# A vision tower on eight cores: mixing per pair, steps closer together, a new order of the last pairs, and filler matmuls behind the last group's steps

## The chip, the cores and the metric

The kernel runs on the 8 cores of one Trainium2 chip. The batch has 64 images and each core finishes 8 of them; the cores exchange nothing. The metric is the device time of the slowest core in microseconds. TensorE (PE) does the matrix products, VectorE (DVE) element-wise work and scans, ScalarE (ACT) functions and copies, GpSimd (POOL) small jobs, and SyncE (SP) issues the loads.

## The reference

Each of 64 patches of an image has its own three weight matrices of 768 x 192:

```python
q = jnp.einsum('bnf,nfd->bnd', flat, Wq) + bq      # k and v alike
scores = jnp.einsum('bnd,cnd->nbc', q, k) / jnp.sqrt(jnp.float32(ATT))
attn = jnp.einsum('nbc,cnd->bnd', jax.nn.softmax(scores, axis=-1), v)
ln = (attn - mu) / jnp.sqrt(var + EPS) * ln_g + ln_b
att = ln + flat @ p1_w + p1_b
h = att @ w0 + b0          # then w1, w2, w3, w4: no function between them
proj = h + att @ p2_w + p2_b
return jax.nn.softmax(proj, axis=2)
```

Attention goes over the 64 images of the batch, patch by patch, so every core needs k and v of all 64 images, and q of its own 8. A class token is set ahead of the 64 tokens. Then comes a scan over the tokens with 16 states for each of 192 channels, around a residual connection:

```python
delta = softplus(x @ Wd.T + bd); Bt = x @ WB.T; Ct = x @ WC.T
h = exp(-delta * lam) * h + delta * Bt;  y = h * Ct;  out = y.reshape(192 * 16) @ Wout.T + bout
```

and last a layer norm, a rounding to int8, a product with an int8 matrix and a second residual connection.

## The kernel before

**Folding.** Since w0 to w4 have no function between them, PE first multiplies them into one matrix (step `fold`: `w3t` by `w4`, `w2t` by that, `w1t`, `w0t`, and `p1t`). The matrices lie in memory that is used for other things later: `w3t`, `w4` and `w0t` in the third slot of `ring`, `w2t` in `work`, `w1t` in `wout`.

**Pairs.** The 64 patches go by in 32 pairs. `ring` holds the weights of three pairs (`RING`); those of one pair come in four loads, two for k and q together (`in_wkq`, 1152 KB each) and two for v (`in_wv`, 576 KB each). The images (`in_x`) come for two pairs at a time. SP issues all loads in one queue, and waits before a load until PE is done with the memory (`kq_done`, `v_done`). Step `kq` makes k for 64 and q for 8 images in bank `ps_kq`; ACT copies it; `turn` transposes; DVE adds biases; `score` multiplies, DVE and ACT do the softmax; `place` turns it and ACT copies it to `probT`; `v` makes the values in `ps_v`, which ACT copies to `v_sb`. All products are fp32; each of them shows as two records in the trace.

**Groups.** After 8 pairs a group has 16 tokens x 8 images = 128 rows. Step `mix` multiplies `probT` by `v_sb` into `ps_mix`. There are four such groups and a small one of the class token. The steps of a group then follow in a fixed order: `center`, `attn_turn`, `project` and `soften` (layer norm, product with the folded matrix, softmax, layer norm: the result is `xs`), `token_turn`, `step_size` (products for delta, B and C), `split`, `stack`. Then come batches of state tiles. A group has 24 tiles of 128 rows (8 channels x 16 states). For each batch, `spread` copies delta to 128 rows by a product with a 0/1 matrix, `decay` is the input product on DVE (L961) and the exponential on ACT (L767), `scan` is L969, `read` multiplies the state by C (L979), and `output` multiplies by `wout` into `ps_o`. A batch may have 4 tiles (512 columns), since 512 columns fill a PSUM bank. Last are `quantise`, `quant_turn`, `ffn`, `finish`, `store`.

**Order.** `schedule()` writes one list of steps, and every engine goes through it and does its share of each. `group_hooks()` cuts a group's steps into hooks, and between the parts of the pairs one hook is put in. An empty hook (`wait`) leaves a gap. So the steps of groups 1 to 3 lie between the pairs of the next group; those of the last group have nothing beside them. In its last batches all but DVE wait for DVE.

In step `split` delta is in fp32, but the 0/1 product takes bf16. So DVE cuts delta into three bf16 parts, and ACT and DVE bring them to `d_stack` by nine copies (step `stack`).

Of the kernel before, what the change touches and what calls it, by code (L numbers as in the profile page):

```python
# [12 lines left out]
ALU = mybir.AluOpType  # L13
# [10 lines left out]
KT = 6  # L24
# [19 lines left out]
CLASS_AT = 3  # L44
SCAN_LAG = 2
SCAN_TILES = BANK // (max(GROUP_PAIRS) * 2 * OWN)
assert sum(GROUP_PAIRS) == NPAIR and max(GROUP_PAIRS) * 2 * OWN <= 128 and not any(n % 2 for n in GROUP_PAIRS)


class Group:  # L50


    def __init__(self, index, first_pair, pairs, first_token, batches_before):
# [4 lines left out]
        starts = [0, *range(SCAN_TILES // 2, NT, SCAN_TILES), NT]  # L58
# [23 lines left out]
def group_hooks(g):  # L82

    wait = [[]]
    hooks = []
    if g.np:
        hooks += [["center"]] + 2 * wait + [["attn_turn"], ["project", "soften", "step_bias"]] + 2 * wait
    else:
        hooks += [["soften", "step_bias"]] + wait
    hooks += [["token_turn"], ["step_size", "split"]] + wait + [["stack"]]  # L90
    for i in range(g.nb + SCAN_LAG + 2):
        step = [("spread", i), ("scan", i - SCAN_LAG), ("decay", i), ("read", i - SCAN_LAG), ("output", i - SCAN_LAG - 2)]
        hooks.append([(name, j) for name, j in step if 0 <= j < g.nb])
    hooks += [["quantise"]] + 3 * wait + [["quant_turn"], ["ffn", "finish"], ["store"]]
    return [[(s if isinstance(s, tuple) else (s, 0)) + (g,) for s in hook] for hook in hooks]


def schedule():
# [3 lines left out]
    for n in range(NPAIR + 1):  # L102
        if n == CLASS_AT:
            waiting += group_hooks(GROUPS[0])
        for part in range(3):
            if n < NPAIR:
                order.append(("kq", part, n))
# [4 lines left out]
            if part == 2 and n - 1 in ends:  # L112
                order.append(("mix", 0, ends[n - 1]))
            if part == 2 and n < NPAIR:
                order.append(("copy_kq", 0, n))
                if n + 1 in ends:
                    order.append(("copy_own", 0, ends[n + 1]))
            if waiting and n < NPAIR:
                order += waiting.pop(0)
        for part in range(3):  # L120
            if n:
                order.append(("v", part, n - 1))
            if part == 0 and n < NPAIR:
# [3 lines left out]
            if part == 1 and n < NPAIR:  # L127
                order.append(("score", 0, n))
            if part == 2 and n - 1 in ends:
                order.append(("mix", 1, ends[n - 1]))  # L130
                if n < NPAIR:
                    waiting += group_hooks(ends[n - 1])
            if waiting and n < NPAIR:
                order += waiting.pop(0)
    for hook in waiting + group_hooks(GROUPS[-1]):
        order += hook
# [19 lines left out]
def vit_tower(nc, a, out):  # L156
    with ExitStack() as ctx:
# [31 lines left out]
        identb = sb("identb", [128, 128], BF16)  # L189

        stack_spread = sb("stack_spread", [DH, QUAD // CT, 128], BF16)
# [28 lines left out]
        d_part = sb("d_part", [DH, 3, 2 * MMAX], BF16)  # L220
        d_stack = sb("d_stack", [DH, 3 * 2 * MMAX], BF16)
        b_rep = sb("b_rep", [128, MMAX])
# [32 lines left out]
        def packed(t, table, name):  # L255
# [19 lines left out]
        ps_w = [psum(f"ps_w{i}") for i in range(3)]  # L275
        OWN_COLS = slice(BANK - D, BANK)
        C_AT = BANK - D
# [7 lines left out]
        w3_loaded = [sem(f"w3_loaded{i}") for i in range(2)]  # L285
# [22 lines left out]
        delta_ready, part0_ready, rest_ready, part1_ready, parts_ready = (  # L308
            sem(s) for s in ("delta_ready", "part0_ready", "rest_ready", "part1_ready", "parts_ready"))
        stacked, part_sum, joined = (sem(s) for s in ("stacked", "part_sum", "joined"))  # L310
# [5 lines left out]
        on_grid = sem("on_grid")  # L316
# [22 lines left out]
        def _(sp):  # L339
            sp.dma_start(w4, a["w4"]).then_inc(w4_loaded, 16)  # L340
            for i in range(2):
                cols = slice(i * KT // 2 * 128, (i + 1) * KT // 2 * 128)
                sp.dma_start(w3t[:, :, cols], a["w3t"][:, :, cols]).then_inc(w3_loaded[i], 16)
            for dst, src in small:
                sp.dma_start(dst, src).then_inc(small_loaded, 16)  # L345
# [4 lines left out]
            for n in range(NPAIR + 1):  # L350
                if n < NPAIR and n % 2 == 0:
                    i = n // 2
                    slot = 2 * (i % XRING)
                    if i >= XRING:
# [3 lines left out]
                                 a["x"][i]).then_inc(x_loaded[i % XRING], 16)  # L358
                if n == RING - 1:
# [3 lines left out]
                if n < NPAIR:  # L363
                    if n >= RING:
                        sp.wait_ge(kq_done, n - RING + 1)
                    for i in range(2):
                        at = ((n % RING) * 3 + i) * PIECE
                        sp.dma_start(ring[:, at:at + PIECE], a["wkq"][n, i]).then_inc(kq_loaded[n % RING][i], 16)  # L368
                if n:
                    if n > RING:  # L370
                        sp.wait_ge(v_done, n - RING)
                    at = ((n - 1) % RING * 3 + 2) * PIECE
                    for i in range(2):
                        sp.dma_start(ring[:, at + i * PIECE // 2:at + (i + 1) * PIECE // 2],  # L374
                                     a["wv"][n - 1, i]).then_inc(v_loaded[(n - 1) % RING][i], 16)
# [8 lines left out]
        def _(pe):  # L384
            def mm(o, l, r, start, stop):
                return nc.tensor.matmul(o, l, r, start=start, stop=stop, skip_group_check=True)  # L386

            def fold(f, wt, m, wt_loaded):

                for i in range(KT):  # L390
                    b = f * KT + i
                    if i * len(wt_loaded) % KT == 0:
# [781 lines left out]
```

## Time and profile before

| | |
|---|---|
| median of 3 runs | 483.36 us (480.03 to 483.62) |
| profiled execution, its own time | 481.98 us |
| span of its slowest core (5) | 480.1 us |
| spans of the 8 cores | 476.7 to 480.1 us |
| PE, DVE, ACT busy | 82%, 30%, 22% of the span |
| read from HBM | 138.12 MB |

The span goes from a core's first to its last instruction; the profiled execution took 1.9 us more than the span of its slowest core. All rows further down are of core 5. Times in them are microseconds from the start of the span.

### The profile page before, as it was taken

To read this page: it belongs to the slowest core of one execution; us is meant where nothing else is said; L and a number is where in the kernel's file an instruction comes from. 1 tells how busy PE (TensorE), PEld (TensorE's weight loads), DVE (VectorE), ACT (ScalarE), POOL (GpSimd) and SP (SyncE) were. 2 spreads that over 40 slices of the span, in tenths; PEclk is the share of its full clock that TensorE was granted. 3 is DMA by queue.
4 is the path that set the end of the run, shared out by engine and by line. 5 is a ranking of instruction groups with operands and counts; after the bars stand their busy time and mean duration, and the time that the engine had idled before them with its cause. 6 is when DMAs were issued, how large, how long until landed. Compare 5 with 4: busy or idle time off the path is not lost.

```text
span 480.1 us, 10924 instructions; the slowest of 8 cores (476.7 to 480.1 us)
## 1 busy us (share of the span) xinstructions
PE 391.5 (82%) x4520; PEld 293.1 (61%) x4520; DVE 142.2 (30%) x383; ACT 104.9 (22%) x356; POOL 26.0 (5%) x94
## 2 busy tenths in 40 slices
PE   0699999798875979997759699997596999968473
PEld 0699977575644656865546477775454777745462
DVE  3000011132200318920102159311012594102395
ACT  1011111143110126311101164111011540201450
POOL 0000010000100010000000200000002000000100
PEclk9899999799987989998969789999697899969578
DMA  6999999999999999999999999999999999970000
GB/s 196 264 317 335 316 328 324 331 335 321 331 336 330 331 333 331 336 329 319 336 329 331 334 334 324 341 330 317 339 342 331 325 336 321 333 240 4 1 1 8
DMA packets 25030, 139.22 MB, mean 290 GB/s; under 512 B 2883, under 2 KB 5718, under 8 KB 16406
## 3 DMA queue, kind: packets, MB, share of 16 engines
q1 hardware_dynamic: 24390, 138.13, 87.6%
q8 instruction: 37, 0.61, 0.5%
q10 hardware_dynamic: 592, 0.40, 0.3%
q14 instruction: 11, 0.09, 0.1%
HBM read 138.12 MB, written 0.40 MB: 288 GB/s over the span
## 4 chain that ended last, share of the span: by engine, by line
PE 38%; DMA 29%; SPq 22%; DVE 4%; ACT 3%; issue 3%; POOL 1%; POOLq 0%; ACTq 0%; DVEq 0%
DMA ring<-in_wkq 27%; PE ps_w L386 13%; PE ps_kq L386 10%; SPq L368 8%; PE ps_o L386 7%; SPq L374 6%; PE ps_v L386 5%; SPq L357 4%; SPq L380 3%; DMA bffn_bc<-in_bffn 3%; ACT d_stack L757 2%; PE ps_att L386 1%; DVE work L979 1%; DVE work L969 1%; SPq L345 1%
## 5 line engine op out<-in xcount | busy, mean ns | idle before, releaser
L386 PE MATMUL ps_kq<-ring,xring 128*8 128x96 f32 (+1 forms) x2304 | 132.7, 307 | 49.4 <-DMA ring<-in_wkq 49.1
L386 PEld LDWEIGHTS ps_kq<-ring,xring 128*8 128x8 f32 (+1 forms) x2304 | 96.8, 117 | 72.5 <-issue 65.0
L386 PE MATMUL ps_v<-ring,xring 128*64 128x192 f32 x768 | 84.9, 344 | 0.0
L873 DVE TENSOR_TENSOR kT_sb<-ps_att,p 96x256 f32<-96x256 f32 x32 | 13.4, 420 | 179.9 <-PE ps_att L490 179.9
L386 PEld LDWEIGHTS ps_v<-ring,xring 128*64 128x64 f32 x768 | 47.5, 139 | 20.8 <-issue 13.3
L386 PE MATMUL ps_o<-wout,work 128*128 128x192 f32 (+1 forms) x240 | 42.2, 340 | 3.5 <-DVE work L979 3.5
L767 ACT ACTIVATE work<-ps_w,neglam 128x128 f32<-128x128 f32 (+1 forms) x120 | 32.5, 349 | 30.0 <-DVE work L961 29.9
L386 PEld LDWEIGHTS ps_o<-wout,work 128*128 128x128 f32 (+1 forms) x240 | 32.4, 173 | 7.4 <-DVE work L979 4.8
L969 DVE TENSOR_TENSOR_SCAN work<-work 128x544 f32<-128x544 f32 (+3 forms) x35 | 32.9, 939 | 0.0
L719 ACT ACTIVATE probT<-ps_att 128x16 f32<-128x16 f32 x32 | 5.9, 186 | 116.9 <-PE ps_att L386 116.9
L386 PE MATMUL ps_w<-ring 128*128 128x192 f32 x72 | 15.3, 382 | 15.9 <-DMA ring<-in_w3t 11.6
L979 DVE TENSOR_TENSOR work<-work,ps_mix 128x512 f32<-128x512 f32 (+3 forms) x35 | 27.7, 791 | 0.3
L708 ACT ACTIVATE prob<-ps_att,smax 40x64 f32<-40x64 f32 x32 | 9.9, 309 | 75.0 <-DVE smax L884 74.7
L386 PEld LDWEIGHTS ps_w<-ring 128*128 128x128 f32 x72 | 14.7, 232 | 16.1 <-issue 16.1
L697 ACT ACTIVATE kq_sb<-ps_kq 128x288 f32<-128x288 f32 x32 | 13.2, 413 | 42.3 <-PE ps_kq L386 42.3
L961 DVE TENSOR_TENSOR work<-ps_w,b_rep 128x512 f32<-128x512 f32 (+3 forms) x35 | 18.0, 515 | 11.0 <-PE ps_w L386 10.6
L1077 POOL COPY xown<-xring 128x96 f32<-128x96 f32 x32 | 8.3, 289 | 216.7 <-DMA xring<-in_x 151.1
L386 PE MATMUL ps_w<-d_stack,stack_spread 96*128 96x128 bf16 (+1 forms) x120 | 12.6, 226 | 6.8 <-ACT d_stack L757 5.8
L490 PE MATMUL ps_att<-ident,kq_sb 128*96 128x128 f32 x96 | 17.2, 289 | 0.5 <-ACT kq_sb L697 0.5
L386 PEld LDWEIGHTS ps_w<-d_stack,stack_spread 96*128 96x128 bf16 x120 | 7.9, 105 | 12.1 <-issue 11.4
L490 PEld LDWEIGHTS ps_att<-ident,kq_sb 128*96 128x96 f32 x96 | 9.1, 128 | 9.8 <-issue 6.0
L386 PEld LDWEIGHTS ps_att<-pick,prob 40*64 40x64 f32 x128 | 7.0, 149 | 12.5 <-issue 9.9
(145 smaller groups left out, 326.7 us busy)
## 6 DMA issues: line engine op xcount, KB each, us to landing
ring<-in_wkq SPq DMA_DIRECT2D x64, 1152.0 KB, 27.5
ring<-in_wv SPq DMA_DIRECT2D x64, 576.0 KB, 27.7
xring<-in_x SPq DMA_DIRECT2D x16, 768.0 KB, 28.4
ring<-in_w3t SPq DMA_DIRECT2D x2, 1152.0 KB, 11.8
work<-in_w2t SPq DMA_DIRECT2D x1, 2304.0 KB, 18.1
wout<-in_w1t SPq DMA_DIRECT2D x1, 2304.0 KB, 24.1
wout<-in_wout SPq DMA_DIRECT2D x1, 2304.0 KB, 14.4
ring<-in_w SPq DMA_DIRECT2D x1, 576.0 KB, 4.8
```

The lines of the kernel that those rows point to most:

```text
L357: sp.dma_start(xring[:, slot:slot + 2, :, :, :].rearrange("p n k e c -> p (n k e c)"), a["x"][i]).then_inc(x_loaded[i % XRING], 16)
L368: sp.dma_start(ring[:, at:at + PIECE], a["wkq"][n, i]).then_inc(kq_loaded[n % RING][i], 16)
L374: sp.dma_start(ring[:, at + i * PIECE // 2:at + (i + 1) * PIECE // 2], a["wv"][n - 1, i]).then_inc(v_loaded[(n - 1) % RING][i], 16)
L380: sp.dma_start(bv_ring[0:g.M, g.g % 2, :], a["bv"][OWN * (g.t0 - 1):OWN * (g.t0 - 1) + g.M, :]).then_inc(bv_loaded[g.g % 2], 16)
L386: return nc.tensor.matmul(o, l, r, start=start, stop=stop, skip_group_check=True)
L490: last = nc.tensor.transpose(ps_att[0:DH, i * 128:(i + 1) * 128], kq_sb[:, i * DH:(i + 1) * DH], ident[:, :])
L697: fn(kq_sb[:, :], ps_kq[:, 0:D + DH], ACT.Copy).wait_op(kq_done, n + 1, "sem-ge").then_inc(kq_copied, 1)
L767: last = fn(segments(a_buf, g, j, j + 1)[:, :, 1:], ps_w[i % 3][:, (j - j0) * g.M:(j - j0 + 1) * g.M].rearrange("p (b t) -> p b t", t=g.T) ...
L873: v.tensor_tensor(kT_sb[:, :, :, :].rearrange("p h e c -> p (h e) c"), ps_att[0:DH, 0:256].rearrange("p (i c) -> p i c", c=NB), bk[:, n, : ...
L961: v.tensor_tensor(in_tiles(segments(db_buf, g, j0, j1)[:, :, 1:]), rep, b, ALU.mult).wait_op(rep_ps, g.b0 + i + 1, "sem-ge").then_inc(inpu ...
L969: v.tensor_tensor_scan(h_buf[:, j0 * w:j1 * w], a_buf[:, j0 * w:j1 * w], db_buf[:, j0 * w:j1 * w], 0.0, ALU.mult, ALU.add).wait_op(decay_r ...
L979: v.tensor_tensor(y_buf[:, j0 * g.M:j1 * g.M].rearrange("p (j t b) -> p j b t", t=g.T, b=OWN), in_tiles(segments(h_buf, g, j0, j1)[:, :, 1 ...
```

## The change

1. **First loads.** The eight small loads move from SP's queue to ACT's. `w3t` is loaded in three parts by rows of the product (6 KB in a row for a partition) and no longer in two by columns (1.5 KB), and `first_fold` accumulates all six outputs at once as the parts land. The k and q weights of pair 2 are issued after the first fold, no longer after the third.
2. **Mixing.** `mix` is done pair by pair. Before, three quadrants of a group were mixed in one step and the last in another.
3. **Hooks.** `group_hooks` has fewer empty hooks, `OUTPUT_LAG` is 1 where it was 2, and the batches are 2, 2, 4, 4, 4, 4, 2, 2 tiles (before 2, 4, 4, 4, 4, 4, 2).
4. **Delta.** `spread` is an fp32 product that reads `delta` itself. The parts, `stack` and its nine copies are gone. Delta is worked out in two halves in two banks, and B and C are both copied to SBUF (`bc_rep`); before, C was read from PSUM.
5. **Reading order.** `read` writes `y_buf` in the order in which it reads (image, token); before, it wrote it in the order (token, image), with a step of 8 elements. A permuted identity (`by_row`) brings the residual to the same order, and the store turns it back.
6. **Last pairs.** SP issues the values of pair 30 ahead of k and q of pair 31. On PE the values of pair 30 come ahead of k and q of pair 31, whose q products are split in two halves.
7. **Filler.** In the last group `keep_busy` puts bf16 products of 512 columns that nobody reads behind PE's steps.

```diff
-CLASS_AT = 3
+CLASS_AT = 4
+BUSY_BEHIND = {"mix": 2, "attn_turn": 2, "project": 11, "token_turn": 3, "step_size": 1, "spread": 1, "output": 11, "quant_turn": 2}
+OUTPUT_LAG = 1
...
-        starts = [0, *range(SCAN_TILES // 2, NT, SCAN_TILES), NT]
+        starts = [0, SCAN_TILES // 2, *range(SCAN_TILES, NT, SCAN_TILES), NT - SCAN_TILES // 2, NT]
...
-            for dst, src in small:
-                sp.dma_start(dst, src).then_inc(small_loaded, 16)
...
+                if n == NPAIR - 1:
+                    load_values(n - 1)
+                if n < NPAIR:
+                    if n == RING - 1:
+                        sp.wait_ge(fold_ps, KT)
...
+            def keep_busy(count):
+
+                for _ in range(count):
+                    mm(ps_kq[:, :].rearrange("p (i c) -> p i c", c=128), identb[:, :],
+                       identb[:, :].unsqueeze(1).to_broadcast([128, BANK // 128, 128]), True, True)
...
+            def mix(n):
...
+                pe.wait_ge(placed, n + 1)
+                last = mm(ps_mix[QUAD * q:QUAD * (q + 1), 0:D + 1], probT[:, 2 * q + side, :], v_sb[:, 2 * q + side, :], False,
+                          side == 1).wait_op(v_copied, n + 1, "sem-ge")
...
-                    last = mm(ps_w[i % 3][:, cols], stack_spread[:, q, :], d_stack[:, at:at + g.M], True, True)
+                    last = mm(ps_w[i % 3][:, cols], spread[rows, q, :], delta[rows, h * g.M:(h + 1) * g.M], True, True)
...
+            for dst, src in small:
+                act.dma_start(dst, src).then_inc(small_loaded, 16)
...
-                v.tensor_tensor(y_buf[:, j0 * g.M:j1 * g.M].rearrange("p (j t b) -> p j b t", t=g.T, b=OWN),
+                v.tensor_tensor(y_buf[:, j0 * g.M:j1 * g.M].rearrange("p (j b t) -> p j b t", t=g.T, b=OWN),
```

The list of a core's PE work from the values of pair 30 to the last mixing, before. `ps_v` is the values (4 or 12 products), `ps_kq` k (64x192) and q (8x96), `ps_att` the transposes, scores and placing:

```order
L386 MATMUL ps_kq<-ring,xring 64x192 x12
L386 MATMUL ps_att<-pick,prob 64x16 x2
L386 MATMUL ps_kq<-ring,xring 8x96 x24
L386 MATMUL ps_v<-ring,xring 64x192 x4
L490 MATMUL ps_att<-ident,kq_sb 96x128 x3
L386 MATMUL ps_v<-ring,xring 64x192 x4
L386 MATMUL ps_att<-kT_sb,qT_sb 8x64 x4
L386 MATMUL ps_v<-ring,xring 64x192 x4
L386 MATMUL ps_att<-pick,prob 64x16 x2
L386 MATMUL ps_mix<-v_sb,probT 32x193 x6
L386 MATMUL ps_v<-ring,xring 64x192 x12
L386 MATMUL ps_mix<-v_sb,probT 32x193 x2
```

The same place on PE in the changed kernel, from the second half of k of pair 31 on:

```order
L417 MATMUL ps_kq<-ring,xring 64x192 x6
L417 MATMUL ps_kq<-ring,xring 8x96 x12
L417 MATMUL ps_v<-ring,xring 64x192 x6
L537 MATMUL ps_att<-ident,kq_sb 96x128 x3
L417 MATMUL ps_v<-ring,xring 64x192 x2
L417 MATMUL ps_att<-kT_sb,qT_sb 8x64 x4
L417 MATMUL ps_v<-ring,xring 64x192 x4
L417 MATMUL ps_att<-pick,prob 64x16 x2
L417 MATMUL ps_mix<-v_sb,probT 32x193
L417 MATMUL ps_kq<-identb 128x512 x2
L591 MATMUL ps_w<-ident,attn 96x128 x2
```

The 12 value products of pair 30 and six of the mixing products are no longer behind the last k weights, and half of the q products of pair 31 have moved ahead of them.

DVE in the last group from delta to the second read, before:

```order
L926 SCALAR_TENSOR_TENSOR delta<-ps_w,dexp 96x256
L931 CAST d_part<-delta 96x256
L932 TENSOR_TENSOR delta<-delta,d_part 96x256
L934 CAST d_part<-delta 96x256
L935 TENSOR_TENSOR d_part<-delta,d_part 96x256
L941 COPY d_stack<-d_part 32x256 x3
L961 TENSOR_TENSOR work<-ps_w,b_rep 128x16x16
L961 TENSOR_TENSOR work<-ps_w,b_rep 128x32x16
L969 SCALAR_TENSOR_TENSOR work<-work 128x272
L961 TENSOR_TENSOR work<-ps_w,b_rep 128x32x16
L979 TENSOR_TENSOR work<-work,ps_mix 128x2x8x16
```

and in the changed kernel:

```order
L980 SCALAR_TENSOR_TENSOR delta<-ps_w,dexp 96x128
L980 SCALAR_TENSOR_TENSOR delta<-ps_o,dexp 96x128
L997 TENSOR_TENSOR work<-ps_w,bc_rep 128x16x16 x2
L1005 SCALAR_TENSOR_TENSOR work<-work 128x272
L997 TENSOR_TENSOR work<-ps_w,bc_rep 128x32x16
L1013 TENSOR_TENSOR work<-work,bc_rep 128x256
L1005 SCALAR_TENSOR_TENSOR work<-work 128x272
```

Seven DVE instructions between delta and the first input product are gone, and the scan is given a second small batch.

## Rows read from the trace of the kernel before

**Rows 1.** Page, part 2: 40 slices of 12 us

```profile
DMA  6999999999999999999999999999999999970000
GB/s 196 264 317 335 316 328 324 331 335 321 331 336 330 331 333 331 336 329 319 336 329 331 334 334 324 341 330 317 339 342 331 325 336 321 333 240 4 1 1 8
```

**Rows 2.** Windows: busy us of PE, PEld, DVE, ACT, POOL, PEclk, DMA share, GB/s

```profile
2.00:11.00 9.00, 0.00 (x0) 0.00 (x0) 4.09 (x19) 0.35 (x1) 0.00 (x0) 1.00 0.81 222
...
15.00:18.00 3.00, 2.22 (x14) 1.92 (x12) 0.00 (x0) 0.00 (x0) 0.00 (x0) 1.00 0.93 107
...
100.00:400.00 300.00, 253.38 (x3179) 181.79 (x3176) 98.57 (x261) 72.18 (x252) 17.28 (x57) 0.90 1.00 331
...
424.00:433.00 9.00, 7.13 (x80) 5.12 (x82) 0.00 (x0) 0.51 (x2) 0.00 (x0) 0.51 0.53 189
```

**Rows 3.** Chain that ended last, from 400 us: start, us, what

```profile
401.97 25.95 DMA ring<-in_wkq
...
440.86 0.43 DVE attn L895
...
443.19 0.43 DVE e_sb L907
...
446.17 0.56 DVE xs L821
...
455.50 0.42 DVE work L961
...
471.12 2.23 PE ps_o L386 x12
...
477.74 0.36 DVE o_sb L1007
```

**Rows 4.** Timeline of the last pairs; then issue and landing of pair 31's values

```profile
412.81 1.15 PE L386 MATMUL ps_kq<-ring,xring 128*64 128x192 f32 x12
...
428.05 2.19 PE L386 MATMUL ps_kq<-ring,xring 128*64 128x192 f32 x12 [1.42 <-DMA ring<-in_wkq]
...
430.50 2.11 PE L386 MATMUL ps_kq<-ring,xring 128*8 128x96 f32 x48
...
413.07 0.81 SPq L374 DMA_DIRECT2D ring<-in_wv  x2
...
DMA to landing us min/median/max: 19.1/19.6/20.1
```

**Rows 5.** Timeline from the turned tokens to delta, last group

```profile
446.77 0.66 PE L547 MATMUL ps_w<-ident,xs 128*96 128x128 f32 x2 [3.02 <-DVE xs L821]
...
447.47 0.38 ACT L734 ACTIVATE xsT<-ps_w 96x256 f32<-96x256 f32 x1 [2.90 <-PE ps_w L547]
447.90 2.15 PE L386 MATMUL ps_w<-xsT,p 96*96 96x128 f32 x8 [0.47 <-ACT xsT L734]
...
451.27 0.26 ACT L747 ACTIVATE b_rep<-ps_w 128x128 f32<-128x128 f32 x1
451.40 0.42 DVE L926 SCALAR_TENSOR_TENSOR delta<-ps_w,dexp 96x256 f32<-96x256 f32 x1 [4.16 <-ACT dexp L744]
```

**Rows 6.** Groups by form, 440 to 480 us (busy, mean ns), and one output batch

```profile
L969 DVE TENSOR_TENSOR_SCAN work<-work 128x544 f32<-128x544 f32 x5 | 6.3, 1258 | 0.0
L979 DVE TENSOR_TENSOR work<-work,ps_mix 128x512 f32<-128x512 f32 x5 | 5.3, 1067 | 0.0
L961 DVE TENSOR_TENSOR work<-ps_w,b_rep 128x512 f32<-128x512 f32 x5 | 3.3, 667 | 0.0
...
468.91 1.57 PE L386 MATMUL ps_o<-wout,work 128*128 128x192 f32 x8 [0.83 <-DVE work L979]
```

**Rows 7.** Windows of the last group: PEclk is the third number from the end

```profile
440.00:444.00 4.00, 2.77 (x14) 1.39 (x12) 1.73 (x5) 0.81 (x3) 0.74 (x2) 1.00 0.00 0
444.00:447.00 3.00, 0.23 (x1) 0.24 (x2) 1.34 (x5) 0.55 (x2) 1.93 (x6) 0.61 0.00 0
...
461.00:473.00 12.00, 8.52 (x45) 7.39 (x46) 11.19 (x14) 3.22 (x12) 0.00 (x0) 0.97 0.00 1
```

More of the change, by code:

```diff
@@ L86, in group_hooks @@
     if g.np:
-        hooks += [["center"]] + 2 * wait + [["attn_turn"], ["project", "soften", "step_bias"]] + 2 * wait
+        hooks += [["center"]] + 0 * wait + [["attn_turn"], ["project", "soften", "step_bias"]] + 1 * wait
     else:
         hooks += [["soften", "step_bias"]] + wait
-    hooks += [["token_turn"], ["step_size", "split"]] + wait + [["stack"]]
-    for i in range(g.nb + SCAN_LAG + 2):
-        step = [("spread", i), ("scan", i - SCAN_LAG), ("decay", i), ("read", i - SCAN_LAG), ("output", i - SCAN_LAG - 2)]
+    hooks += [["token_turn"], ["step_size", "split"]] + 1 * wait
+    for i in range(g.nb + SCAN_LAG + OUTPUT_LAG):
+        step = [("spread", i), ("scan", i - SCAN_LAG), ("decay", i), ("read", i - SCAN_LAG),
+                ("output", i - SCAN_LAG - OUTPUT_LAG)]
         hooks.append([(name, j) for name, j in step if 0 <= j < g.nb])
-    hooks += [["quantise"]] + 3 * wait + [["quant_turn"], ["ffn", "finish"], ["store"]]
+        hooks += 0 * wait if g is not GROUPS[-1] else []
+    hooks += [["quantise"]] + 2 * wait + [["quant_turn"], ["ffn", "finish"], ["store"]]
     return [[(s if isinstance(s, tuple) else (s, 0)) + (g,) for s in hook] for hook in hooks]
@@ L101, in schedule, with hook @@
     ends = {g.last: g for g in GROUPS if g.np}
-    for n in range(NPAIR + 1):
+    final = NPAIR - 1
+    def hook():
+        if waiting:
+            order.extend(waiting.pop(0))
+    for n in range(final):
         if n == CLASS_AT:
@@ L126, in schedule @@
                 order.append(("copy_v", 0, n - 1))
-            if part == 1 and n < NPAIR:
+            if part == 1:
                 order.append(("score", 0, n))
             if part == 2 and n - 1 in ends:
[L130 to L136, printed above, removed]
+                order.append(("mix", 0, n - 1))
+                waiting += group_hooks(ends[n - 1])
+            hook()
+    last = ends[final]
+    for part in range(3):
+        order.append(("v", part, final - 1))
+        if part == 1:
+            order.append(("place", 0, final - 1))
+            order.append(("mix", 0, final - 2))
+        hook()
+    order.append(("copy_v", 0, final - 1))
+    order.append(("kq", 0, final))
+    hook()
+    order.append(("mix", 0, final - 1))
+    order.append(("kq", 1, final))
+    order.append(("copy_kq", 0, final))
+    order.append(("v", 0, final))
+    order.append(("turn", 0, final))
+    order.append(("v", 1, final))
+    order.append(("score", 0, final))
+    order.append(("v", 2, final))
+    order.append(("copy_v", 0, final))
+    order.append(("place", 0, final))
+    order.append(("mix", 0, final))
+    for steps in waiting + group_hooks(last):
+        order += steps
     return order
@@ L454, in kq @@
                         pe.wait_ge(kq_copied, n)
+                chunks = range(part * KT // 2, (part + 1) * KT // 2) if n == NPAIR - 1 else range(KT) if part == 2 else ()
                 if part < 2:
@@ L460, in kq @@
                                k == 0, k == KT - 1)
-                else:
-                    for k in range(KT):
+                if chunks:
+                    for k in chunks:
                         x = xring[:, n % (2 * XRING), k, :, :]
```

246 lines of the change are left out of this document (117 added, 129 removed).

## The prediction

> **What bounds the kernel now.** I read the 40 slices first, then windows, then the chain that ended last, then its end in order of time. The slices [rows 1] cut the run into three. From slice 2 to slice 35 the DMA engines are 90% busy or more and move some 330 GB/s. In the middle the share is 1.00 at 331 GB/s, while PE is busy 253.4 of 300 us [rows 2]. So the middle is a stream of weights, and nothing that engines do there moves the end as long as they keep up. PE has 15% to spare. Two stretches are left: the start, where the stream isn't yet full, and the end, after it. The chain [rows 3] says where the stream stops counting: the second half of the k and q weights of pair 31 lands at 427.9 (401.97 + 25.95). From there to the end of the span, 52 us, no load matters but the last values.
>
> The chain's end has five stretches: 427.9 to 440.86 the last pairs, to 446.73 normalising up to `xs`, to 455.50 step sizes and stacking, to 473.35 the batches, to 478.10 quantising and the output. The store and what lies around the span (481.98 - 478.10 = 3.9 us) stay.
>
> **1. First loads.** From 2 to 11 us the engines move 222 GB/s at a share of 0.81, from 15 to 18 us 107 GB/s at 0.93 [rows 2]. Against 331 GB/s the first stretch loses 9 x 109 / 331 = 3.0 us, of which 9 x 0.19 = 1.7 us is idle engines. The second loses 3 x 224 / 331 = 2.0 us; there the engines are busy, so it is small packets. Moving the small loads to ACT's queue lets SP issue its large ones earlier, which fills idle time, and `w3t` in rows of 6 KB makes fewer packets. The small packets stay as they are. Lower bound of the gain: nothing, if the start is bound by something else. Upper bound: 3.0 us, or 5.0 if the small packets vanished in idle time. I take 1.8, near the idle time, since that is what an earlier issue can fill. The Trainium skill ("DMA: Bandwidth & Descriptors", section "Issuing engines are not separate DMA queues") says that loads issued by several engines run on the same 16 DMA engines and that this saves only the issuing time. By it the 2.0 us of small packets would stay in full, which no row here can show by itself.
>
> PE ends its folding earlier, but what is gained there is only waited out: pair 3's weights come by the stream. SP's new place for pair 2's weights can't starve the stream, since it takes a wait away. The stream's end moves by 1.8 us and no more.
>
> **2. The middle.** fp32 `spread` products cost PE more. Eight fp32 records of 96 to 128 columns took 2.15 us at half clock [rows 5], so some 1.1 at full clock for the four tiles of a batch; the bf16 ones can't be dearer than that, nor below nothing. For 24 tiles that is at most 6 x 1.1 = 6.6 us per group, where a group has 94 us of stream (8 pairs of 3.9 MB at 331 GB/s), of which PE has 15% or 14 us to spare. Mixing per pair is the same count of products. Closer hooks make PE wait at most for the softening, some 3.5 us a group. The two make 10 us a group, less than the 14. The stream hides them, so they are worth 0; without that cover the three groups that lie beside pairs would cost up to 30 us.
>
> **3. Last pairs.** Now after 427.9: k (12 records, 2.19), q (48 records, 2.11), values of pair 30 with turn and score, mixing, values of pair 31, mixing: 13.0 us, half of it at half clock, since the same 12 records take 1.15 at full clock [rows 4]. In the new order what follows the landing L of pair 31's second half is k 2.2, q 24 records 1.05, half the values 2.2 (at half clock), turn 0.6, bias 0.6, score 0.4, maximum and exponential 0.8, placing and its copy 0.5, mixing 0.4: some 8.8 us. But L is later: the values of pair 30 (1.15 MB) are now ahead of it. At 331 GB/s that is 3.5 us; yet the stream's end is the same, 433 us (413.07 + 20.1, [rows 4]), and the last windows carry only 189 GB/s at a share of 0.53 [rows 2], which says that most engines are done and a few late ones end it. I take 2.4 us: L = 430.3. Then mixing ends at 439.1 in place of 440.9: a gain of 1.8. Bounds: 0.5 if L = 431.4 and 0.2 is lost in the waits, 4.2 if L didn't move at all.
>
> **4. Normalising.** The same chain of instructions on DVE, ACT and POOL. On PE there are now fillers: 2 behind mixing, 2 behind the first turn, 11 behind the projection. No row shows a bf16 record of 512 columns. Bounds: above, 12 records of 192 columns take 1.15 us at full clock [rows 4], so 0.5 ns a column and 0.26 us for 512; below, nothing. Eleven are then at most 2.8 us, plus 0.6 of bias products queued behind them. The window is from 443.19 to 446.73, 3.5 us [rows 3]. They fit, by 0.1 us at the upper bound. At half clock they take 5.4 and `token_turn`, queued behind them, is 2.5 us late. What the fillers are to give is the clock: PE was idle from 444 until 446.77 and its granted clock fell (0.61 in that window, [rows 7]). With fillers that idle time is under a microsecond, so I take the clock as full (2.4 GHz) from there on. Stretch: 0.
>
> **5. Step sizes.** Now 446.73 to 455.50: 8.8 us. New, at full clock: turn 0.4 (now 0.66), copy 0.4, fillers 3 x 0.25 beside that copy, so 0.3 late, first half of the delta products 0.55 (half of 8 records of 2.15, at twice the clock). ACT: three functions of 128 columns, each 0.3 (between the 0.26 of 128 columns and the 0.38 of 256, [rows 5]), 0.9. PE meanwhile does the second half and B and C (12 records, 1.6), so ACT's copy of B and C starts some 2.5 us after `xs` is turned and takes 0.4; then the second half's three functions 0.9 and its delta 0.3, which DVE has ahead of its first input product. Sum: 0.9 + 2.5 + 0.4 + 0.9 + 0.3 + 0.2 between = 5.2. Gain 3.6. Bounds: 2.5 with all of PE's part at half clock, 4.2 without the fillers' part. The nine copies and four splits are off the path altogether; PE's `spread` 0 (4 records, 0.5, after 2.5 + 0.25) is ready before DVE is.
>
> **6. Batches.** Now 455.50 to 473.35 = 17.85 us, with DVE busy 11.19 of 12 us in 461 to 473 [rows 7]: DVE is the bound. A batch of 4 tiles is scan 1.26, input 0.67, read 1.07 [rows 6]. Input and read are both a product of 512 fp32 pairs; what differs is that the read writes with a step of 8 elements and takes C from PSUM. Both go. Bounds of the new read: 1.07 and 0.67; I take 0.67, since fp32 input (PSUM and SBUF, written in order) is its nearest row. Six batches' worth x 0.40 = 2.4 less. The eighth batch costs the fixed part of three instructions, some 0.5. So DVE gives 1.9. Next is PE: 8 output records 1.57 [rows 6] and 8 spread records 1.1 are up to 2.7 a batch, against DVE's 2.6 less some overlap, 2.3. The small batches at both ends leave PE time, but in the middle it may be late by some tenths: I take 1.7. Bounds: 0.3 (six x 2.7 + 1.3 at the start) and 2.4. The Trainium skill ("TensorE: Matmul & The Clock Gate", section "Weight-path perf modes — Fast Weight Load (FWL) and DoubleRow") says that the fast weight load is not for fp32; this speaks against the fp32 spread, and by it the gain would go toward the lower end.
>
> **7. End.** 4.75 us now. Two small PE steps at full clock give 0.3 if eleven fillers (at most 2.9) end before the quantised rows are ready, about 2.9 after the last output; at half clock they are 2.7 late. I take 0.3. The store's rows stay 768 bytes: 0.
>
> **Sum:** 1.8 + 1.8 + 0 + 3.6 + 1.7 + 0.3 = 9.2. 481.98 - 9.2 = 472.8. The profiled execution lies 1.4 under the median of the three runs, which spread over 3.6; I forecast 473.
>
> **The rivals.**
> *A, late weights:* the start gives nothing and L moves by the full 3.5 us. For it: the last loads are what the new order delays. Then 1.8 + 1.3 less: 476. Chance 0.14.
> *B, a fuller start:* the small packets fall into idle time and L hardly moves. For it: share 0.81. 2 + 1.5 more: 469.5. Chance 0.12.
> *C, late fillers:* the clock is at half when the eleven behind the projection and the eleven behind the output start; 2.5 + 2.7 = 5.2 late, 478. Against it: the clock was full from 440 to 444 [rows 7]. Chance 0.06.
> *D, slower than before:* PE at half clock through the batches. Then 3.0 of output and 2.2 of spread are 5.2 a batch against DVE's 2.3; six are 31 us in place of 16, and with C's 5 it is 493. It decides as soon as PE's batch is over some 2.6 us, so with any clock under full; the clock did stay full from 461 on with PE busy 8.5 of 12 us [rows 7], which speaks against it. Chance 0.04.
> *E, the change does not do what it says:* new waits on PE (mixing per pair waits for `placed` and `v_copied`) eat the last pairs' and the steps' gains: 480. Against it: mixing trails by two pairs. Chance 0.04.
> The forecast, 471 to 475.5, has 0.60.
>
> **How the numbers follow.** What a measurement of this kernel can tell from no change is about 1%, 4.8 us. Faster by more (under 478.5): 0.60 + 0.14 + 0.12 and half of C, less a little for the run's spread, 0.86. Within 1%: 0.09. Slower: 0.05. The range leaves out D, E and the edge of B and C: 468.5 to 478.5, which takes in the bounds of terms 1, 3 and 6 one at a time.
>
> **What would show it.** In the changed kernel's profile: GB/s of the first slice well over 196 and the last k and q weights landing 0 to 2 us later than 427.9 on the span's clock; 331 GB/s in the middle; `attn` at about 437.5 (440.86 - 1.8 - 1.8); from `xs` to the first input product 5.2 us; reads of 512 columns at 0.67; granted clock 1.00 from `attn` to the last output; from the first input product to the last output product 16.1. The prediction is wrong if the clock falls in the last group, if reads stay at 1.07, or if DMA share falls under 1.00 between 60 and 400 us.

## The result, and the profile after

The change made the kernel slower by half a percent. Over 20 runs of each the medians are 484.35 us after and 482.19 us before; the ratio is 1.0049, with a 95% interval of 1.0028 to 1.0070. In some executions all cores of a die are slower at a lower clock; ratios and their intervals, here and below, leave those out, while a median in us is of all runs. The forecast was 473, at least 468.5 and at most 478.5. The profiled execution of the changed kernel took 485.14 us, with spans from 471.0 to 483.6 us on the eight cores (before: 476.7 to 480.1).

That one core ends at 471.0 and another at 483.6 is the first thing to see: something differs between cores that run the same program. The page's slices, of core 4, the slowest, answer to [rows 1]:

```profile
PEclk9989999798999699999959999998798999999558
DMA  7999999999999999999999999999999999920000
GB/s 197 274 313 328 316 350 318 328 332 329 336 327 332 334 336 334 329 336 327 332 330 339 328 337 333 331 333 333 332 329 333 330 342 339 325 106 0 2 0 8
```

The stream is what it was in the middle, and ends somewhat earlier (106 GB/s in slice 36 where it was 240, though that slice begins 3 us later here, since the span is longer). But slices 38 and 39, 12 us each, have the clock at half. The windows answer to [rows 2] (busy us of PE, PEld, DVE, ACT, POOL, then clock, DMA share, GB/s; PEld is the loading of PE's weights). They are of core 4, and those of [rows 2] of core 5:

```profile
2.00:11.00 9.00, 0.00 (x0) 0.00 (x0) 4.27 (x20) 1.28 (x1) 0.00 (x0) 1.00 0.88 230
11.00:15.00 4.00, 2.58 (x8) 2.62 (x9) 0.00 (x0) 0.00 (x0) 0.00 (x0) 1.00 1.09 273
15.00:18.00 3.00, 3.00 (x15) 3.00 (x15) 0.00 (x0) 0.00 (x0) 0.00 (x0) 1.00 0.96 178
...
100.00:400.00 300.00, 274.85 (x3302) 200.98 (x3302) 91.53 (x262) 69.31 (x244) 18.70 (x64) 0.94 1.00 333
```

The chain that ended last, answering to [rows 3]. Each line is start, us, what:

```profile
408.09 21.37 DMA ring<-in_wkq
429.59 1.81 PE ps_kq L417 x36
...
438.36 0.43 DVE e_sb L958
...
441.34 0.39 DVE xs L870
...
450.25 2.00 PE ps_w L417 x8
452.26 0.54 PE ps_kq L417
452.80 2.00 PE ps_w L417 x8
...
462.60 2.86 PE ps_o L417 x8
...
470.61 5.77 PE ps_o L417 x24
...
480.46 0.36 DVE o_sb L1041
```

Up to `xs` the core is ahead of before (441.34 against 446.17 [rows 3]). Then the chain runs through PE alone: 8 spread records take 2.00 us, a filler 0.54, 8 output records 2.86. Before, the chain in the batches was DVE's. The windows of the last group, on core 4:

```profile
440.00:444.00 4.00, 3.52 (x19) 2.11 (x17) 1.19 (x5) 0.53 (x2) 1.00 (x4) 1.00 0.00 0
444.00:448.00 4.00, 4.00 (x18) 2.98 (x16) 0.39 (x2) 1.90 (x7) 0.00 (x0) 0.83 0.00 0
446.00:447.00 1.00, 1.00 (x5) 0.47 (x4) 0.00 (x0) 0.36 (x2) 0.00 (x0) 0.82 0.00 0
448.00:452.00 4.00, 4.00 (x15) 2.86 (x14) 1.57 (x4) 1.25 (x4) 0.00 (x0) 0.50 0.01 2
...
464.00:468.00 4.00, 4.00 (x14) 3.34 (x13) 2.48 (x4) 1.13 (x4) 0.00 (x0) 0.50 0.00 0
...
472.00:476.00 4.00, 4.00 (x20) 4.00 (x19) 1.79 (x4) 0.00 (x0) 0.00 (x0) 0.76 0.00 0
```

The first 0/1 product on this core starts behind the fall:

```profile
446.81 1.22 PE L417 MATMUL ps_w<-delta,spread 32*128 32x128 f32 x4
```

On core 5, whose span is 471.0 us:

```profile
448.00:452.00 4.00, 4.00 (x26) 3.35 (x26) 4.00 (x8) 2.30 (x8) 0.00 (x0) 1.00 0.02 6
452.00:456.00 4.00, 4.00 (x19) 3.42 (x17) 4.00 (x6) 2.29 (x8) 0.00 (x0) 0.70 0.00 0
456.00:460.00 4.00, 4.00 (x21) 3.33 (x21) 3.18 (x6) 0.71 (x3) 0.00 (x0) 0.87 0.00 0
```

PE is busy 4.00 of 4 us in all of these from 444 us on, and yet on core 4 its clock falls to the lower of its two levels (1.2 GHz, 0.50) at 446.6 us, 0.2 us ahead of the first 0/1 product, and stays there for 27.3 us, nearly to the end of the batches. With half a clock PE does 15 records in 4 us and DVE waits; with a full one, on core 5, it does 26 and DVE is busy 4.00 of 4. The loss of the change is in that difference.

The clock falls on all eight cores: for 17.1 to 27.3 us on seven of them, for 3.4 us on core 5. On three (0, 2 and 4) the fall comes before the first 0/1 product, on the others after it. It can also come back while 0/1 products still run. On core 1 it does so at 462.7, with the last 0/1 products at 465.2:

```profile
462.00:463.00 1.00, 1.00 (x6) 0.56 (x5) 0.39 (x1) 0.00 (x0) 0.00 (x0) 0.64 0.00 0
```

To put cores and kernels side by side, I took five times from the timeline of every core: the landing of the last k and q weights (the start of the product that waits for them), the start of `attn`, of `xs`, of the first input product, of the last layer norm's statistics, and the end of `o_sb`. These are medians over the eight cores of the profiled execution in us, for the batches also the least and the most:

| kernel | landing | attn at | landing to attn | attn to xs | xs to input | batches (least to most) | end |
|---|---|---|---|---|---|---|---|
| before | 427.6 | 439.0 | 11.9 | 5.3 | 9.3 | 17.9 (17.9 to 17.9) | 4.5 |
| after | 428.2 | 434.6 | 6.4 | 5.3 | 6.8 | 26.7 (17.5 to 28.3) | 4.4 |

So the change gains 4.4 us up to `attn` and 2.5 in the step sizes, and loses 8.8 in the batches.

### The profile page after: what moved, and what is told of

It reads as the page before. It is cut to its first block, busy times and chain, and to the rows that moved or that the text cites. A ratio compares the mean times of both kernels' runs of the same rounds, so it can differ in the third digit from the quotient of the medians.

```text
span 483.6 us, 11250 instructions; the slowest of 8 cores (471.0 to 483.6 us)
## 1 busy us (share of the span) xinstructions
PE 430.5 (89%) x4675; PEld 322.6 (67%) x4675; DVE 129.2 (27%) x369; ACT 99.7 (21%) x341; POOL 25.6 (5%) x94
## 4 chain that ended last, share of the span: by engine, by line
PE 58%; DMA 32%; SPq 4%; DVE 1%; issue 1%; POOL 1%; ACTq 1%; ACT 0%; POOLq 0%
DMA ring<-in_wkq 27%; PE ps_w L417 19%; PE ps_kq L417 14%; PE ps_o L417 11%; PE ps_v L417 8%; DMA bffn_bc<-in_bffn 5%; PE ps_att L417 2%; PE ps_mix L417 2%; SPq L411 2%; SPq L399 2%; PE ps_att L537 2%; SPq L370 1%; ACTq L740 1%; PE ps_w L591 1%; POOL rstd L1083 0%
## 5 line engine op out<-in xcount | busy, mean ns | idle before, releaser
L417 PE MATMUL ps_kq<-ring,xring 128*8 128x96 f32 (+1 forms) x2304 | 122.3, 293 | 26.0 <-DMA ring<-in_wkq 26.0
L417 PEld LDWEIGHTS ps_kq<-ring,xring 128*8 128x8 f32 (+1 forms) x2304 | 91.3, 112 | 45.3 <-issue 37.6
L417 PE MATMUL ps_o<-wout,work 128*128 128x192 f32 (+1 forms) x240 | 48.1, 365 | 0.0
L417 PE MATMUL ps_w<-delta,spread 32*128 32x128 f32 (+1 forms) x240 | 42.5, 313 | 0.0
L417 PEld LDWEIGHTS ps_w<-delta,spread 32*128 32x128 f32 x240 | 34.8, 215 | 10.0 <-issue 9.4
L417 PEld LDWEIGHTS ps_o<-wout,work 128*128 128x128 f32 (+1 forms) x240 | 36.7, 190 | 3.9 <-issue 2.0
L1005 DVE TENSOR_TENSOR_SCAN work<-work 128x272 f32<-128x272 f32 (+3 forms) x40 | 34.0, 851 | 0.1
L997 DVE TENSOR_TENSOR work<-ps_w,bc_rep 128x256 f32<-128x256 f32 (+3 forms) x40 | 19.2, 479 | 45.1 <-PE ps_w L417 45.1
L417 PEld LDWEIGHTS ps_w<-ring 128*128 128x128 f32 x72 | 13.7, 217 | 12.4 <-issue 12.4
L1013 DVE TENSOR_TENSOR work<-work,bc_rep 128x256 f32<-128x256 f32 (+3 forms) x40 | 19.1, 476 | 0.3
L417 PE MATMUL ps_mix<-v_sb,probT 128*32 128x193 f32 x64 | 17.0, 349 | 1.7 <-ACT v_sb L763 1.3
```

What stands on the lines that cost most here:

```text
L997: v.tensor_tensor(in_tiles(segments(db_buf, g, j0, j1)[:, :, 1:]), rep, b, ALU.mult).wait_op(rep_ps, g.b0 + i + 1, "sem-ge").then_inc(inpu ...
L1005: v.tensor_tensor_scan(h_buf[:, j0 * w:j1 * w], a_buf[:, j0 * w:j1 * w], db_buf[:, j0 * w:j1 * w], 0.0, ALU.mult, ALU.add).wait_op(decay_r ...
L1013: v.tensor_tensor(y_buf[:, j0 * g.M:j1 * g.M].rearrange("p (j b t) -> p j b t", t=g.T, b=OWN), in_tiles(segments(h_buf, g, j0, j1)[:, :, 1 ...
```

## The experiments

They ran on another chip, on which the kernel before takes 477.3 to 479.2 us, some 4 us less; so of times expected in us the differences count. Each ratio is to before on that chip. Theory A: the fp32 0/1 products of 32 rows let the clock fall, and at half clock they and the output products make PE the bound. Theory B: any fp32 products like these do, whatever their rows. Theory C: the clock falls by chance.

**The changed kernel again.** No edit.

> The changed kernel once more, beside the kernels with 96 rows on the same chip. Theory A (the 0/1 products of 32 rows let the clock fall): batches 24 to 28 us on most cores, 2% to 3% slower than the next kernels with 96 rows, and 0 to 1% slower than before. Rival (the first comparison of the 96-row kernel owed its gain to the chip): within 1% of the 96-row kernels.

483.07 us, ratio 1.0041 (1.0004 to 1.0078), batches 26.7 us (23.8 to 28.3); on cores 0 to 3 alone 24.9 to 28.3. In this execution no core is spared. Theory C in the form "one core in eight is spared" has no support. In 4 of the 20 runs of the result one core ended 3.9 us or more ahead of the next, at 471.0 to 473.0 us; what spares it is open.

**96 rows in each 0/1 product.**

```diff
-        delta = sb("delta", [DH, 2 * MMAX])
+        delta = sb("delta", [DH, 3, 2 * MMAX])
...
+                v.memset(delta[:, :, :], 0.0).then_inc(delta_zero, 1)
...
+                        last = v.scalar_tensor_tensor(delta[rows, third, cols], STEP_BANKS[h][rows, 0:g.M], 0.0, dexp[rows, cols],
...
-                    last = mm(ps_w[i % 3][:, cols], spread[rows, q, :], delta[rows, h * g.M:(h + 1) * g.M], True, True)
+                    last = mm(ps_w[i % 3][:, cols], spread[:, q, :], delta[:, third, h * g.M:(h + 1) * g.M], True, True)
```

> The changed kernel, but its 0/1 products use all 96 rows: delta is written by thirds into a buffer that is zero elsewhere, so each product takes 96 rows (64 of them zero) where it took 32. The number of products, their columns and their time at a given clock stay; DVE gets two more small instructions for each half of delta, about 0.6 us on the path. Theory A (the clock falls in the last group because of what these products of 32 rows ask of PE): the granted clock stays full or falls for less time, the batches take 18 to 20 us, the kernel 474 to 478. Theory B (any fp32 products of this size with a weight load each let it fall, whatever their rows): batches 25 to 28 us and 483 to 486, as in the changed kernel. Theory C (the clock falls only by chance of when it is looked at, one core in eight is spared): the same as B.

471.0 us, ratio 0.985 (0.978 to 0.992). The batches take 16.5 us on every core (16.5 to 16.6), where I had expected 18 to 20. The clock is full in them, but for the first 0.6 to 1.0 us on four cores. Core 2, the slowest of that execution, by windows:

```profile
444.00:448.00 4.00, 3.22 (x26) 2.78 (x25) 2.77 (x7) 1.85 (x7) 0.00 (x0) 1.00 0.01 2
448.00:452.00 4.00, 3.76 (x27) 3.27 (x25) 4.00 (x8) 2.44 (x9) 0.00 (x0) 1.00 0.02 4
452.00:456.00 4.00, 3.18 (x19) 2.99 (x20) 4.00 (x6) 2.12 (x8) 0.00 (x0) 1.00 0.00 0
456.00:460.00 4.00, 3.35 (x21) 2.87 (x20) 3.97 (x7) 1.25 (x4) 0.00 (x0) 1.00 0.00 0
```

PE is less busy here (3.2 to 3.8 of 4 us) than on core 4 of the changed kernel (4.00), and its clock holds. DVE is the bound again. On cores 0, 4, 5 and 7 the clock does fall, 0.4 to 0.8 us ahead of the first 0/1 product, but it is back after 3.4 us, with 0/1 products on PE. Core 0, three windows and then the first 0/1 product in its timeline:

```profile
439.00:440.00 1.00, 1.00 (x6) 0.90 (x5) 0.55 (x2) 0.00 (x0) 0.00 (x0) 0.93 0.00 0
440.00:441.00 1.00, 1.00 (x5) 0.80 (x5) 0.00 (x0) 0.50 (x2) 0.00 (x0) 0.50 0.00 0
443.00:444.00 1.00, 1.00 (x9) 0.91 (x8) 0.70 (x3) 0.88 (x4) 0.00 (x0) 0.87 0.00 0
...
440.68 1.06 PE L417 MATMUL ps_w<-delta,spread 96*128 96x128 f32 x4
```

So what differs from the changed kernel is less that the clock falls than how long it stays down. Theory A says that the batches are short, B doesn't. But the edit also moves DVE's work (`xs` to input is 7.5 us, not 6.8), which the next run takes out.

**The control: the same buffer and DVE instructions, 32 rows.** Against the kernel above:

```diff
-                    last = mm(ps_w[i % 3][:, cols], spread[:, q, :], delta[:, third, h * g.M:(h + 1) * g.M], True, True)
+                    rows = slice(QUAD * third, QUAD * (third + 1))
+                    last = mm(ps_w[i % 3][:, cols], spread[rows, q, :], delta[rows, third, h * g.M:(h + 1) * g.M], True, True)
```

> Control of the 96-row kernel: delta is written by thirds into the same zeroed buffer by the same DVE instructions, but each 0/1 product takes only its 32 rows. Instructions, their columns and every wait are those of the 96-row kernel; only the rows differ. Theory A (rows): the clock falls as in the changed kernel, batches 24 to 28 us, 478 to 485. Rival (the later start or the other timing of the batches is what kept the clock in the 96-row kernel): batches 16.5 us, 470 to 472.

483.45 us, ratio 1.012 (0.998 to 1.026), batches 25.4 us (23.0 to 27.7). All four runs (481.33 to 488.6) lie above the four of the kernel with 96 rows (469.34 to 477.57). Core 4 of it:

```profile
444.00:448.00 4.00, 4.00 (x20) 2.96 (x18) 2.08 (x6) 2.30 (x8) 0.00 (x0) 0.79 0.00 0
448.00:452.00 4.00, 4.00 (x15) 3.12 (x15) 3.00 (x7) 1.52 (x7) 0.00 (x0) 0.50 0.02 6
```

`xs` to input is 7.5 us in both. Nothing but the rows differs, and 9 us of batches come with them: the clock is at half for 17.1 to 27.3 us on the eight cores here, and for 3.4 us or not at all with 96 rows. That 32 rows keep it down is the cause of the loss, and is shown. Two things are not. Why the clock falls in the first place, with PE busy, is open. And the rows also change the time of a product: at full clock eight records take 1.15 us with 32 rows (core 5 of the changed kernel) and 1.05 with 96. That is 0.1 us a batch; core 5 of the changed kernel, which paid it and had 3.4 us of half clock, took 17.5 us for its batches.

**bf16 in the 0/1 products.** It leaves out the two lower parts of delta.

```diff
-        spread = sb("spread", [DH, QUAD // CT, 128])
+        spread = sb("spread", [DH, QUAD // CT, 128], BF16)
...
-        delta = sb("delta", [DH, 2 * MMAX])
+        delta = sb("delta", [DH, 2 * MMAX], BF16)
```

> The changed kernel with delta and the 0/1 matrix in bf16, so that a 0/1 product is one record and not two. It leaves out the two lower bf16 parts of delta (its precision), everything else stays. Theory B (PE's time is what counts: fp32 products with their weight loads make PE the bound, and at half clock so by far): at half clock a batch of PE is then 2.9 of output and some 0.6 of spread, 3.5 us in place of 5.0, and batches take 18 to 21 us; the clock comes back in them as it did before the change; 473 to 477. Theory A (32 rows): the products still use 32 rows but take a quarter of the time; also 473 to 477. Rival D (PE's time isn't what makes the batches long): no change, 483 to 486.

469.49 us, ratio 0.984 (0.977 to 0.990), batches 16.5 us, where 18 to 21 were expected. The clock falls here too, on seven cores 2 to 4 us after the first input product and on core 6 ahead of it, for 6.8 us (10.2 on core 6), and comes back in the batches; with the short products DVE stays the bound all the while. So 32 rows alone are not enough for the loss: it took fp32 products of 32 rows, which fill PE's time. Which of the two, the rows or the time, brings the clock back sooner here this run can't tell, as both theories expected it.

**No filler**, in the changed kernel.

```diff
-BUSY_BEHIND = {"mix": 2, "attn_turn": 2, "project": 11, "token_turn": 3, "step_size": 1, "spread": 1, "output": 11, "quant_turn": 2}
+BUSY_BEHIND = {"mix": 0}
```

> The changed kernel without any filler product. Theory A and B (fillers hold the clock up to the step sizes, not beyond): the clock falls some 5 us earlier, in the softmax stretch after the projection; step sizes take 2 us more, batches 26 to 28 us and not much more, since they are at half clock already, the last steps 0.3 us more: 485 to 488. Rival (fillers do harm, since they delay PE's own work at half clock): 481 to 484.

478.23 us, ratio 1.0019 (0.999 to 1.005): about that of the changed kernel (1.0041), as their intervals overlap. Batches 24.9 us, step sizes 7.1. The clock does fall earlier, in the softmax stretch, but in the batches it was at half already, and the three fillers among the spreads (0.54 us each, chain above) are saved. My expectation of 485 to 488, slower than the changed kernel, missed; it lacked that saving.

**A filler behind every spread.**

```diff
-                elif n is GROUPS[-1] and step in BUSY_BEHIND and (step != "output" or i == n.nb - 1) and (step != "spread" or i < 3):
+                elif n is GROUPS[-1] and step in BUSY_BEHIND and (step != "output" or i == n.nb - 1):
```

> The changed kernel with one filler product behind every spread of the last group, where it had them behind the first three. Theory A and B (the clock falls for want of enough work between weight loads): five more fillers of 512 columns raise it somewhat; if they are enough the clock stays full, batches take 19 us and the kernel 475; if not, five of 0.43 us at half clock are added to a PE that is the bound: 486 to 487. Theory C (chance): 486 to 487 on most cores, one or two spared.

482.07 us, ratio 1.0037 (0.999 to 1.009), batches 24.8 us (19.8 to 29.0). Five more fillers neither held the clock nor did they cost what I had put down. In this execution it came back sooner on some cores (after 6.8 us on core 3); that the fillers did this is not shown, as the cores of one kernel differ as much.

**96 rows and no filler.** The two edits together.

> The kernel with 96-row 0/1 products, without any filler. Theory A (rows alone hold the clock once it is full, but nothing brings it through the softmax stretch): the clock falls there, step sizes take 9 us in place of 7.5; in the batches it comes back after some us, which cost PE-bound time: 18 to 20 us in place of 16.5: 3 to 5 us slower than with fillers. Rival (fillers are not needed once the products have 96 rows): within 1 us of the kernel with fillers. Second rival (without fillers 96 rows do not bring the clock back): batches 25 us, as the changed kernel.

471.65 us, ratio 0.987 (0.984 to 0.990), batches 17.8 us, step sizes 7.8. The clock falls in the softmax stretch, as forecast, and comes back in the batches by itself, after 13.7 to 17.1 us. Its price is 1.3 us there and 0.6 in the rest by the traces, where I had expected 3 to 5; the two ratios don't tell the kernels apart. So by the traces the fillers are worth some 2 us in this kernel, and the runs show no more than that.

**96 rows and the old order of the last pairs**, on SP and PE.

```diff
-                if n == NPAIR - 1:
-                    load_values(n - 1)
...
-                for k in ((0, 1, 2), (3,), (4, 5))[part] if n == NPAIR - 1 else (2 * part, 2 * part + 1):
+                for k in (2 * part, 2 * part + 1):
```

> The kernel with 96-row 0/1 products, and the order of the last pairs as before the change, on SP and on PE (mixing stays per pair). Reading of the two traces: the new order gives 5 us, since PE does pair 30's values in the wait for pair 31 and its clock stays full; so from the landing of the last k and q weights to the end of mixing 11 to 13 us in place of 6.4, the landing 1 to 2 us earlier, 3 to 5 us slower in all. My forecast's figure: 1.8 us slower. Rival: no difference, as the landing of the values ends it anyway.

473.7 us, ratio 0.992 (0.987 to 0.997), against 0.985 (0.978 to 0.992). The intervals overlap, so the whole kernel's time shows the 2.7 us less surely than the traces: landing to `attn` is 12.5 us (11.6 to 13.0) in place of 6.4, and the landing 0.9 us earlier. Its core 6, the timeline and then a window, with the clock at half:

```profile
423.89 2.19 PE L400 MATMUL ps_kq<-ring,xring 128*64 128x192 f32 x12 [2.54 <-DMA ring<-in_wkq]
...
426.33 2.11 PE L400 MATMUL ps_kq<-ring,xring 128*8 128x96 f32 x48
...
429.01 1.46 PE L400 MATMUL ps_v<-ring,xring 128*64 128x192 f32 x8
...
424.00:425.00 1.00, 1.00 (x8) 0.84 (x10) 0.00 (x0) 0.00 (x0) 0.00 (x0) 0.50 0.95 378
```

PE waits 2.54 us for the weights and then does the k products in 2.19 us, at half clock. In the changed kernel it has pair 30's values to do in that wait:

```profile
422.49 1.74 PE L417 MATMUL ps_v<-ring,xring 128*64 128x192 f32 x16 [0.63 <-ACT v_sb L763]
...
424.83 0.87 PE L417 MATMUL ps_v<-ring,xring 128*64 128x192 f32 x8
...
426.83 1.81 PE L417 MATMUL ps_kq<-ring,xring 128*64 128x192 f32 x36 [1.13 <-DMA ring<-in_wkq]
...
429.59 1.81 PE L417 MATMUL ps_kq<-ring,xring 128*64 128x192 f32 x36 [0.63 <-DMA ring<-in_wkq]
```

No wait is longer than 1.13 us and 36 records, k and half of q, take 1.81; the clock is full there on all eight cores. It isn't always: in the kernel with 96 rows, cores 1, 4 and 5 waited 2.1 to 2.5 us for one of these loads, had 3.4 us of half clock, and cores 1 and 5 took 7.2 and 8.0 us from the landing to `attn`.

**96 rows and the small loads on SP's queue.**

```diff
+            for dst, src in small:
+                sp.dma_start(dst, src).then_inc(small_loaded, 16)
             sp.dma_start(w2t, a["w2t"]).then_inc(w2_loaded, 16)
...
-            for dst, src in small:
-                act.dma_start(dst, src).then_inc(small_loaded, 16)
```

> The kernel with 96-row 0/1 products, and the eight small loads back on SP's queue between w3t and w2t. My forecast's term: the stream ends 1 to 1.8 us later (part of the 1.8 is the new shape of the w3t loads, which stays). Rival: no difference over 0.5 us in where the last k and q weights land, since the small loads cost the DMA engines the same wherever they are issued.

470.05 us, ratio 0.985 (0.982 to 0.987), against 471.0 and 0.985. Moving these loads gives nothing that shows. The last k and q weights landed 2.2 us later in this execution (424.1 against 421.9), but in the other runs with the change's loads that landing lies anywhere from 421.9 to 425.0, so it decides nothing.

**96 rows and the old write order of `read`**, C still in SBUF. The residual and the store go back with it.

```diff
-                v.tensor_tensor(y_buf[:, j0 * g.M:j1 * g.M].rearrange("p (j b t) -> p j b t", t=g.T, b=OWN),
+                v.tensor_tensor(y_buf[:, j0 * g.M:j1 * g.M].rearrange("p (j t b) -> p j b t", t=g.T, b=OWN),
```

> The 96-row kernel with y written in the old order (token, image), a step of 8 elements; the residual and the store as before the change. C still comes from SBUF. Theory S (the step of the write made the read of 512 columns 1.07 us): reads 1.05 to 1.07, batches 16.5 + 2.0 = 18.5 us, 1.5 to 2.5 us slower than with the new order. Theory P (C in PSUM made it so): reads 0.68, no difference.

473.28 us, ratio 0.988 (0.982 to 0.995), batches 18.2 us. The read of 512 columns (mean ns at the end) in this kernel, then in the one with 96 rows and the new order:

```profile
L1018 DVE TENSOR_TENSOR work<-work,bc_rep 128x512 f32<-128x512 f32 x4 | 4.3, 1080 | 0.0
```

```profile
L417 PE MATMUL ps_w<-delta,spread 96*128 96x128 f32 x48 | 6.7, 276 | 0.8 <-ACT work L816 0.8
...
L1019 DVE TENSOR_TENSOR work<-work,bc_rep 128x512 f32<-128x512 f32 x4 | 2.7, 680 | 0.0
L1003 DVE TENSOR_TENSOR work<-ps_w,bc_rep 128x512 f32<-128x512 f32 x4 | 2.7, 666 | 0.0
```

It is the step of the write and not C's place in PSUM: theory S. The ratio's interval overlaps that of the 96-row kernel; the batches, 18.2 us on all cores against 16.5, show it.

The kernels with 96 rows beat both kernels of the case; with the new order of the last pairs and of the reads they are 1.3% to 1.5% faster than before.

## Why the prediction was wrong, step by step

**The bound.** Right: the middle moves 333 GB/s at a share of 1.00, and PE's 274.85 busy us in place of 253.4 cost nothing. 333 in place of 331 GB/s would be 300 x 2 / 331 = 1.8 us; where it comes from was not looked into, and executions with the same loads differ as much.

**1. First loads, 1.8 forecast.** Mis-sized. One core against another misleads here, so I take means over the eight. From 15 to 18 us the engines now move 221 GB/s and not 151, and from 2 to 11 us 246 and not 233, but from 18 to 25 us 287 and not 311. Over the first 60 us it is 287 against 286, which is 60 x 1 / 331 = 0.2 us. That the small packets have only moved, with their cost, fits this and was not measured by itself. With the small loads put back nothing is lost that shows. This agrees with the Trainium skill ("DMA: Bandwidth & Descriptors", section "Issuing engines are not separate DMA queues"), where I had counted only part of its rule: by it I should have taken nearly nothing. I had priced idle share as if an earlier issue could fill it all.

**3. Last pairs, 1.8 forecast.** The landing is where I put it (428.2 for 428.5), but 8.8 us from there to `attn` are 6.4. I had k and q at half clock, because before they ran so; yet with the work that the change moves into the wait the clock stayed full on all cores of this execution. Up to `attn` 4.4 us are gained, 3.6 were forecast for terms 1 and 3.

**4. Normalising, 0.** Right: 5.3 and 5.3. Eleven fillers take 2.54 us (2.8 was the bound), and the clock is full throughout on all eight cores.

**5. Step sizes, 3.6 forecast, 2.5 measured.** The term that is off is PE's. I halved the 2.15 us of 8 records at half clock. At full clock the trace has

```profile
442.68 1.13 PE L417 MATMUL ps_w<-xsT,p 96*96 96x128 f32 x4
443.63 1.11 PE L417 MATMUL ps_o<-xsT,p 96*96 96x128 f32 x4
...
444.56 2.04 PE L417 MATMUL ps_w<-xsT,wbc 96*128 96x128 f32 x8
...
446.64 0.38 ACT L809 ACTIVATE bc_rep<-ps_w 128x256 f32<-128x256 f32 x1 [1.84 <-PE ps_w L417]
```

that is 0.23 us a record from start to start. In the changed kernel without fillers, core 0, the clock is at half there and the same eight records take as long:

```profile
437.96 2.04 PE L417 MATMUL ps_w<-xsT,wbc 96*128 96x128 f32 x8
```

So these products do not follow the clock; halving their time was the error. They read `xsT` with a step of 8 elements; that this is why was not tried. ACT's copy of B and C starts 4.0 us after `xs` is turned and copied, where I had 2.5.

**6. Batches, 1.7 gained forecast, 8.8 lost measured.** This is the step that failed. The sentence, in term 4, was: "With fillers that idle time is under a microsecond, so I take the clock as full (2.4 GHz) from there on." The idle time was as forecast and the clock fell all the same, with PE busy in every microsecond. At half clock eight spread and eight output records take 2.00 + 2.86 = 4.9 us a batch, PE is the bound, and the batches take 26.7 us in place of the 16.1 forecast. I had read one row, where the clock fell while PE stood idle [rows 7], as the only way in which it falls. The Trainium skill ("TensorE: Matmul & The Clock Gate", section "HAM oscillation — how this bites in real kernels") puts the rule as having no long idle gaps of PE; by it this kernel would have kept its clock. The measurement decides: a PE without gaps lost it in the changed kernel and in the control, for up to 27.3 us with 0/1 products of 32 rows, and in the kernel with 96 rows too, for 3.4 us on four cores. DVE's own part was forecast well. With the clock full the batches take 16.5 us (16.1 forecast), the read 0.68 (0.67), and the stepped write is worth 1.7 (1.9).

**Rival D** had this mechanism and its price: PE at half clock: 5.2 us a batch against DVE's 2.3, 31 us for six, where 28.3 is the most that a core took. It got a chance of 0.04, on the row that showed the clock full with PE busy 8.5 of 12 us. That row was taken with bf16 products of 96 rows in it. The change replaced just those products, so the row could not speak for the kernel after. Nor did the clock stay full through the batches before: on every core it was at half for their first 6 to 8 us (on core 5 until 461.7, where the row begins), which cost nothing, as DVE was the bound.

**7. End, 0.3 forecast.** 0.1 measured. The eleven fillers fit (2.54 us).

## What to carry to other kernels

A row that shows PE's clock full speaks for the products that ran in it. When a change replaces them, ask how many rows the new ones take and how long they keep PE, and price the stretch at both clocks. When fp32 0/1 products take a few rows each, the remaining rows can be set to zero at no cost in PE time, for two more small DVE instructions a half of delta (0.7 us here); this turned 0.5% slower into 1.5% faster. And if cores that run one program end far apart, compare the granted clock of the fastest and the slowest, stretch by stretch, before anything else.

## What the runs showed of the hardware that was not expected

- PE's clock fell from 2.4 to 1.2 GHz with PE busy 4.00 of 4 us. With fp32 products of 32 rows mixed with fp32 output products of 128 rows it stayed down for 17.1 to 27.3 us on seven of eight cores (3.4 on one), and on all eight in the control. With the same products over 96 rows, 64 of them zero, it was down for 3.4 us on 11 of the 32 cores of four kernels, from just ahead of the first 0/1 product, and on the other 21 not at all between `xs` and the end of the batches.
- A VectorE product of 512 fp32 pairs takes 680 ns when it writes in order and 1080 ns when it writes with a step of 8 elements; whether its second operand is in PSUM or SBUF makes no difference that shows (1067 and 1080).
- fp32 products of 96x128 on a stepped moving operand took 0.23 us a record at either clock.
- At full clock eight fp32 records of 32 rows took 1.15 us, eight of 96 rows 1.05: fewer rows were not faster.
